# GNN stack on one core: one unit of GpSimd's rows stored per body of the build and of the first attention pass, and destinations loaded as 96 + 5 rows

## The chip, the core and the metric

The kernel runs on one core of a Trainium2 chip. The metric is the device time of one execution in microseconds; the median of the runs is given. Engines are named as in the profile: PE is TensorE, DVE VectorE, ACT ScalarE, POOL GpSimd, SP SyncE, whose queue (SPq) issues DMAs. On this kernel times repeat within about 0.3%.

## What is computed

Four graph layers over 6250 nodes with 96 features and 200000 edges (`dst` is sorted), each followed by a residual and a normalization:

```python
x = _layernorm(x + _L0_gnn_ref(x, edge_index, ...))   # GAT, 4 heads: softmax over incoming edges, self loops
x = _layernorm(x + _L1_gnn_ref(x, ..., src, dst))     # graph convolution, degrees to the power -0.5
x = _layernorm(x + _L2_gnn_ref(x, edge_index, edge_attr_96, ...))  # attention with edge features
x = _layernorm(x + _L3_gnn_ref(x, edge_index, ...))   # two GCN convolutions
```

The first layer for each edge: `e = leaky_relu(a_src[src] + a_dst[dst])`, `exp` of it against a bound, `h[src]` times that, and a sum over the edges of a destination.

## The kernel before

Edges are taken in steps of 128, 1616 steps in all; 16 steps (four groups of four) are a body, so an attention pass has 101 bodies. A pass needs for each edge a row of a projected node table. The first pass (`body0` on DVE) reads rows that POOL has gathered ahead of time: eight indirect DMAs of 128 rows each (L640) fill one half of `kept_rows`, which is a unit. There are 202 units, two to a body of the pass, and two halves of the buffer. When a unit's gathers have landed, SP stores it in the DRAM tensor `fetch` (`keep_unit`, L441); POOL may fill that half again once the store has landed (`kept`). Later SP loads four times 128 rows of 400 numbers from `fetch` for each body (`load_rows`, L492), each as soon as DVE has finished with that group (`msgs`).

The program's stages, each in its own order on each engine:

- Setup, to about 129 us. SP loads the destinations (L394, 101 rows of 2048 numbers), x, the tail of x, weights and vectors in this order in one queue. DVE finds from the destinations which node block each step belongs to (L1188 on). POOL gathers the steps' sources and destinations. The node table is projected (L1209 on, `project(0)`) and stored. Sources and offsets are turned by PE and copied by DVE into `src_s`, `drel_s`, `lo_s`, `hi_s` (L1259).
- Sort. DVE makes keys of all edges (`make_keys`, L1336) from a second load of source and destination (L433 to L435, released by `ready("sort")`) and sorts them (`sort_keys`). `list_tables` finds the tiles; POOL gathers 34 tiles of sorted keys (`gather_step_keys`, L629), for which DVE waits at L1468.
- Build. 68 bodies of four chunks. For a chunk DVE makes two sets of one-hots (`build_hot`, L1494), PE multiplies them, ACT copies the result (L971) into a ring of four, and SP stores the chunk (`store_chunk`, L469) in `alist`. SP's queue is strictly in order: a chunk behind a `keep_unit` waits until that unit is gathered.
- First attention pass, 101 bodies (`body0`; its first DVE instruction in a group is L1555).
- Three list passes over `alist`, with the second attention pass between them. The change touches none of this.

POOL's program is one list: iotas, then units 0 to 31, the key gathers, then units 32 to 201, each waiting for the half it fills. SP's list decides when a unit is stored: 28 ahead of the sorted keys, 4 behind them, 4 ahead of the build, 44 in the build (none behind the first body of three, one behind each of the other two), which makes 80 (`KEPT_AHEAD`), and 122 in the pass, one behind each body's loads and two behind each fourth.

Of the kernel before, what the change touches and what calls it, by code (L numbers as in the profile page):

```python
# [32 lines left out]
TILE_ROWS = TILES // 16  # L33

# [35 lines left out]
KEPT_SORT, KEPT_KEYS, KEPT_LISTS = 28, 4, 4  # L70
KEPT_BUILD = LBODIES // 3 * 2
KEYS_AFTER = KEPT_SORT + KEPT_KEYS
KEPT_AHEAD = KEYS_AFTER + KEPT_LISTS + KEPT_BUILD
# [44 lines left out]
assert KEPT % 2 == 0 and KEPT_AHEAD % 2 == 0 and KEPT_BUILD % 2 == 0 and 2 * ITERS == KEPT and KEPT_AHEAD + (ITERS - 1) // 8 * 10 >= 2 * ITERS - 2  # L118
# [4 lines left out]
def gnn_stack(nc, ins, out):  # L123
    with ExitStack() as ctx:
# [268 lines left out]
        def _(sp):  # L393
            sp.dma_start(tmp[0:TILE_ROWS, 0:16 * P // D + 1, :].rearrange("p a b -> p (a b)")[:, 0:16 * P].bitcast(I32),  # L394
                         ins["dst"].rearrange("(p t) -> p t", p=TILE_ROWS)).then_inc(s_load_dst, 16)
# [75 lines left out]
            for n in range(KEYS_AFTER, KEYS_AFTER + KEPT_LISTS):  # L471
                keep_unit(n, n % 2)

# [4 lines left out]
            with sp.Fori(0, KEPT_BUILD // 2, 1) as i:  # L478
                for part in range(3):
                    store_body(sp.snap(i * 3 + part))  # L480
                    if part:
                        keep_unit(sp.snap(i + (KEYS_AFTER + KEPT_LISTS) // 2), part - 1)
            for n in range(KEPT_BUILD // 2 * 3 * RING, LBODIES * RING):
                store_chunk(n % RING, n)
# [18 lines left out]
            rounds = (ITERS - 1) // 8  # L503
            with sp.Fori(0, rounds, 1) as k:
                unit = 0
                for b in range(8):
                    load_body(sp.snap(k * 8 + (b + 1)))
                    for _ in range(2 if b % 4 == 3 else 1):
                        keep_unit(sp.snap(k * 5 + (KEPT_AHEAD // 2 + unit // 2)), unit % 2)
                        unit += 1  # L510
            for i in range(rounds * 8 + 1, ITERS):
                load_body(i)
                for n in range(KEPT_AHEAD + rounds * 10 + (i - rounds * 8 - 1), KEPT if i == ITERS - 1 else KEPT_AHEAD + rounds * 10 + (i - rounds * 8)):
                    if n < KEPT:
                        keep_unit(n, n % 2)
# [65 lines left out]
        def _(pool):  # L581
# [37 lines left out]
            pool.wait_ge(s_ready, READY["pass0"])  # L619
            g.iota(pcol, [[P, LCOLS]], base=0, channel_multiplier=1, allow_small_or_imprecise_dtypes=True).then_inc(s_const, 1)  # L620
            g.iota(v49, [[NB, NV]], base=NB, channel_multiplier=0, allow_small_or_imprecise_dtypes=True).then_inc(s_const, 1)
            for a, b in ((0, MORE_AT), (MORE_AT, LS)):
                g.iota(step_row[:, a:b], [[1, b - a]], base=0, channel_multiplier=0, allow_small_or_imprecise_dtypes=True).then_inc(s_const, 1)
# [8 lines left out]
            pool.wait_ge(s_table, TABLE_STORED[0])  # L632
            for n in range(KEPT):
                if n == KEYS_AFTER:
                    gather_step_keys()
# [429 lines left out]
        def _(dve):  # L1065
# [119 lines left out]
            dve.wait_ge(s_load_dst, 16)  # L1185
# [76 lines left out]
            for q in range(GROUPS):  # L1262
                make_onehots(q, q * GROUP)
            dve.wait_ge(s_wrap, 64)
# [233 lines left out]
            def build_chunk(r, i, last=False):  # L1498
# [3 lines left out]
                if not last or r < 2:  # L1502
                    at = i * (RING * CH) + (r + 2) * CH
                    build_hot(r, at if last else dve.snap(at))

            chain(v.memset(sort_src[:, (SB - 1) * P:], 0))
            chain(v.memset(sort_dst[:, (SB - 1) * P:], NO_NODE))
            dve.wait_ge(s_table, TABLE_STORED[0])
            ready("sort")
            make_signs()  # L1510
# [316 lines left out]
```

## Time and profile before

| | us |
|---|---|
| median of 3 runs | 6747.24 (6730.69 to 6751.63) |
| the profiled execution | 6731.0 |
| its span, first to last instruction | 6729.2 |
| PE busy | 5007.4 (74%) |
| DVE busy | 4695.4 (70%) |
| POOL busy | 3602.0 (54%) |
| ACT busy | 2263.4 (34%) |

Busy shares are means over stages with different limits. "Idle before" is the idle time of an engine ahead of an instruction, with what ended it; for POOL "issue" stands for the time in which it issues the next gather.

### The profile page before, as it was taken

How to read it: one execution, taken by the hardware profiler on the slowest of the kernel's cores; microseconds unless marked ns; L12 is line 12 of the kernel's file. 1: busy time of each engine (PE TensorE's matmuls, PEld its weight loads, DVE VectorE, ACT ScalarE, POOL GpSimd, SP SyncE). 2: the span in 40 equal slices, each digit the busy share in tenths (PEclk: the TensorE clock that was granted, in tenths of full speed). 3: DMA queues.
4: the chain of work that ended last, by engine and by line, in shares of the span. 5: the costliest groups of instructions: out<-in, count | busy, mean ns of one | idle time of the engine just before them, and what ended most of it. 6: DMA issues, size and time to landing. Idle time of an engine off the chain costs nothing.

```text
span 6729.2 us, 154648 instructions
## 1 busy us (share of the span) xinstructions
PE 5007.4 (74%) x41308; PEld 4289.7 (64%) x41309; DVE 4695.4 (70%) x13823; ACT 2263.4 (34%) x4082; POOL 3602.0 (54%) x3313
## 2 busy tenths in 40 slices
PE   2111555677888888399978888888888868998997
PEld 1111444567777777377767777777777757776776
DVE  5886788887888887866566666666666666665665
ACT  1000677754444454200044444444444431001000
POOL 3887888867777777000037777777777740000000
PEclk8555667665555555599989999999999978998998
DMA  3222667654444444288824444444444436885886
GB/s 69 59 60 57 242 240 260 255 165 141 139 137 140 139 137 135 64 268 267 261 84 118 118 117 118 118 118 118 118 118 117 118 84 210 268 268 172 267 268 205
DMA packets 758633, 1069.19 MB, mean 159 GB/s; under 512 B 346583, under 2 KB 488567, under 8 KB 758457
## 3 DMA queue, kind: packets, MB, share of 16 engines
q1 hardware_dynamic: 627358, 822.60, 37.8%
q0 software_dynamic: 131200, 245.76, 15.1%
q8 instruction: 26, 0.43, 0.0%
q14 instruction: 49, 0.40, 0.0%
HBM read 831.94 MB, written 235.96 MB: 159 GB/s over the span
## 4 chain that ended last, share of the span: by engine, by line
POOL 47%; PE 26%; issue 14%; DVE 10%; SPq 1%; ACT 1%; DMA 1%; DVEq 0%; POOLq 0%; ACTq 0%
POOL kept_rows L640 24%; POOL gath L650 23%; PE ps L851 14%; PE ps L869 10%; DVE qp L1355 2%; DVE qp L1356 2%; PE ps L679 1%; PE ps L752 1%; PE ps L668 1%; POOL tab L629 0%; SPq L399 0%; DVE tab L1655 0%; DVE tmp L1150 0%; DVE node L1154 0%; DVE node L1147 0%
## 5 line engine op out<-in xcount | busy, mean ns | idle before, releaser
L640 POOL DMA_INDIRECT kept_rows<-table,src_s x1616 | 1994.5, 1234 | 537.0 <-issue 511.5
L650 POOL DMA_INDIRECT gath<-table,src_s x1616 | 1537.9, 952 | 546.8 <-issue 492.5
L726 PE MATMUL ps<-msg,onehot_f 128*128 128x101 f32 (+1 forms) x6464 | 1296.5, 364 | 41.9 <-DVE msg L1535 20.8
L726 PEld LDWEIGHTS ps<-msg,onehot_f 128*128 128x128 f32 x6464 | 1152.8, 268 | 112.8 <-DVE msg L1535 95.2
L851 PE MATMUL ps<-qp,tab 128*128 128x288 bf16 x6120 | 844.0, 287 | 141.4 <-DVEq L1079 141.4
L960 ACT ACTIVATE onehot_f<-onehot 128x512 f32<-128x512 bf16 x808 | 888.6, 1100 | 0.0
L1620 DVE TENSOR_REDUCE msg<-ps 128x96 f32<-128x288 f32 x1473 | 664.4, 451 | 304.6 <-issue 163.3
L1108 DVE TENSOR_TENSOR acc<-acc,ps 128x101 f32 (+1 forms) x3232 | 824.1, 255 | 39.6
L851 PEld LDWEIGHTS ps<-qp,tab 128*128 128x128 bf16 x6120 | 600.3, 98 | 295.3 <-issue 142.1
L964 ACT ACTIVATE msg<-logit 128x16 f32<-128x16 f32 (+1 forms) x808 | 179.7, 222 | 1796.0 <-DVE logit L1737 1125.1
L700 PE MATMUL ps<-ident_bf,onehot 128*128 128x128 bf16 x3232 | 401.8, 264 | 493.5 <-DVE onehot L1087 472.1
L1723 DVE TENSOR_TENSOR tab<-gath,ps 128x384 f32<-128x384 f32 x404 | 223.8, 554 | 779.6 <-DMA gath<-table,src_s 772.1
L789 PE MATMUL ps<-gath,onehot_f 128*128 128x128 bf16 x4352 | 432.5, 272 | 307.7 <-DVE gath L1494 174.1
L971 ACT ACTIVATE tmp<-ps 128x512 bf16<-128x512 f32 x1088 | 555.1, 620 | 184.0 <-DMA alist<-tmp 145.5
L1624 DVE TENSOR_TENSOR acc<-acc,msg 128x96 f32 x1473 | 379.9, 258 | 324.7 <-DVE msg L1620 322.0
L869 PE MATMUL ps<-qp,tab 128*128 x4224 | 606.0, 287 | 0.0
L789 PEld LDWEIGHTS ps<-gath,onehot_f 128*128 128x128 bf16 x4352 | 357.3, 122 | 382.9 <-DVE gath L1494 222.5
L700 PEld LDWEIGHTS ps<-ident_bf,onehot 128*128 128x128 bf16 x3232 | 232.7, 114 | 547.5 <-DVE onehot L1087 523.7
L954 ACT ACTIVATE onehot_t<-ps 128x512 bf16<-128x512 bf16 x808 | 501.9, 621 | 16.3 <-PE ps L700 15.4
L745 PE MATMUL ps<-we,tab 97*128 97x96 f32 x3232 | 477.6, 294 | 22.0 <-ACT tab L978 1.4
L869 PEld LDWEIGHTS ps<-qp,tab 128*128 128x128 bf16 x4224 | 414.3, 98 | 105.4
L745 PEld LDWEIGHTS ps<-we,tab 97*128 97x128 f32 x3232 | 425.8, 205 | 75.7 <-ACT tab L978 75.3
(268 smaller groups left out, 6760.0 us busy)
## 6 DMA issues: line engine op xcount, KB each, us to landing
tab<-alist SPq DMA_DIRECT2D x612, 320.0 KB, 3.1
alist<-tmp SPq DMA_DIRECT2D x272, 512.0 KB, 3.6
tab<-alist SPq DMA_DIRECT2D x528, 256.0 KB, 3.2
fetch<-kept_rows SPq DMA_DIRECT2D x202, 400.0 KB
gath<-fetch SPq DMA_DIRECT2D x404, 200.0 KB
eattr<-in_edge_attr SPq DMA_DIRECT2D x1616, 48.0 KB
onehot_f<-alist SPq DMA_DIRECT2D x153, 288.0 KB, 3.0
onehot_f<-alist SPq DMA_DIRECT2D x132, 256.0 KB, 3.1
```

The costliest lines, as they stand in the source:

```text
L640: pool.indirect_dma_start(kept_rows[:, n % 2, t, :], None, table[0], bass.IndirectOffsetOnAxis(ap=src_s[:, s:s + 1], axis=0)).then_inc(gat ...
L650: pool.indirect_dma_start(gath[:, q * GROUP + j, 0:2 * D], None, table[1], bass.IndirectOffsetOnAxis(ap=src_s[:, s:s + 1], axis=0)).then_i ...
L700: m = nc.tensor.transpose(ps[:, 0, :].bitcast(BF16)[:, t * P:t * P + P], onehot[:, q, t // 2, :, t % 2], ident_bf[:, :])
L726: m = mm(ps[:, 6 + q % 2, t * PITCH:t * PITCH + width], onehot_f[:, q, t, :], source(t), start=True, stop=True)
L745: m = mm(ps[:, 4 + q % 2, t * D:(t + 1) * D], eattr_t[:, q % 2, t, :], we[:, :], start=True, stop=True)
L789: m = mm(ps[:, j, t * P:(t + 1) * P], hot_lo[:, r % 2, u, :, h], hot_d[:, r % 2, u, :, h], start=True, stop=True)
L851: m = mm(ps[:, half, 0:3 * D].rearrange("p (n c) -> p n c", n=3), stream[u][:, hi - u * UNIT_PAIRS, :], qp[:, :, hi * PITCH:hi * PITCH + D ...
L869: m = mm(ps[:, j, 0:3 * D].rearrange("p (n c) -> p n c", n=3), stream[u][:, UNIT_PAIRS + n * LG + t, :], qp[:, :, bass.ds(at[n * LG + t], ...
L960: nc.scalar.activation(onehot_f[:, q, :, :].rearrange("p (u h) d -> p u d h", h=2), onehot[:, q, :, :, :], ACT.Copy).then_inc(onehot_f_rea ...
L971: nc.scalar.activation(made[:, r, j * 4 * P:(j + 1) * 4 * P], ps[:, j, :], ACT.Copy).then_inc(bank_free[j], 1)
L1108: a = v.tensor_tensor(acc[:, bass.ds(w[t], width)], acc[:, bass.ds(w[t], width)], ps[:, 6 + q % 2, t * PITCH:t * PITCH + width], ALU.add)
L1620: v.tensor_reduce(three[:, side, :], ps[:, j, 0:3 * D].rearrange("p (n c) -> p c n", n=3), AX, ALU.add).then_inc(bank_free[j], 1)
```

## The change

Four things. SP loads the destinations in two transfers, rows 0 to 95 and rows 96 to 100. The second load of the edges is released earlier (`ready("sort")` stands behind the first one-hots instead of behind the self terms, with the two memsets that it needs). POOL starts its units when the sources are in `src_s`, and runs the four iotas behind unit 3; the key gathers stand behind unit 33 instead of 31. And SP's list stores 30 units ahead of the sorted keys, 4 behind them, none ahead of the build, one behind each of the 68 bodies of the build (102 in all) and one ahead of the loads of each body of the pass (100).

```diff
@@ -31,6 +31,9 @@
 TILE_ROWS = TILES // 16
+DST_PARTS = ((0, TILE_ROWS // 16 * 16), (TILE_ROWS // 16 * 16, TILE_ROWS))
+IOTAS_AFTER = 4
+SOURCES = 2 + -(-NSC // 4)
 
@@ -67,10 +70,10 @@
 KEY_ONE = 0x3C000000
-KEPT_SORT, KEPT_KEYS, KEPT_LISTS = 28, 4, 4
-KEPT_BUILD = LBODIES // 3 * 2
+KEPT_SORT, KEPT_KEYS = 30, 4
+KEPT_BUILD = LBODIES
 KEYS_AFTER = KEPT_SORT + KEPT_KEYS
-KEPT_AHEAD = KEYS_AFTER + KEPT_LISTS + KEPT_BUILD
+KEPT_AHEAD = KEYS_AFTER + KEPT_BUILD
 MISS = 128.0
@@ -391,8 +394,10 @@
         def _(sp):
-            sp.dma_start(tmp[0:TILE_ROWS, 0:16 * P // D + 1, :].rearrange("p a b -> p (a b)")[:, 0:16 * P].bitcast(I32),
-                         ins["dst"].rearrange("(p t) -> p t", p=TILE_ROWS)).then_inc(s_load_dst, 16)
+            dst_rows = ins["dst"].rearrange("(p t) -> p t", p=TILE_ROWS)
+            for a, b in DST_PARTS:
+                sp.dma_start(tmp[a:b, 0:16 * P // D + 1, :].rearrange("p a b -> p (a b)")[:, 0:16 * P].bitcast(I32),
+                             dst_rows[a:b, :]).then_inc(s_load_dst, 16)
             xv = ins["x"][0:(NB - 1) * P, :].rearrange("(w p) c -> p w c", p=P)
@@ -468,20 +473,14 @@
 
-            for n in range(KEYS_AFTER, KEYS_AFTER + KEPT_LISTS):
-                keep_unit(n, n % 2)
-
             def store_body(i):
 
-            with sp.Fori(0, KEPT_BUILD // 2, 1) as i:
-                for part in range(3):
-                    store_body(sp.snap(i * 3 + part))
-                    if part:
-                        keep_unit(sp.snap(i + (KEYS_AFTER + KEPT_LISTS) // 2), part - 1)
-            for n in range(KEPT_BUILD // 2 * 3 * RING, LBODIES * RING):
-                store_chunk(n % RING, n)
+            with sp.Fori(0, LBODIES // 2, 1) as i:
+                for part in range(2):
+                    store_body(sp.snap(i * 2 + part))
+                    keep_unit(sp.snap(i + KEYS_AFTER // 2), part)
             for r in range(RING):
@@ -500,19 +499,10 @@
                 load_rows(q, 0)
-            rounds = (ITERS - 1) // 8
-            with sp.Fori(0, rounds, 1) as k:
-                unit = 0
-                for b in range(8):
-                    load_body(sp.snap(k * 8 + (b + 1)))
-                    for _ in range(2 if b % 4 == 3 else 1):
-                        keep_unit(sp.snap(k * 5 + (KEPT_AHEAD // 2 + unit // 2)), unit % 2)
-                        unit += 1
-            for i in range(rounds * 8 + 1, ITERS):
-                load_body(i)
-                for n in range(KEPT_AHEAD + rounds * 10 + (i - rounds * 8 - 1), KEPT if i == ITERS - 1 else KEPT_AHEAD + rounds * 10 + (i - rounds * 8)):
-                    if n < KEPT:
-                        keep_unit(n, n % 2)
+            with sp.Fori(0, ITERS // 2, 1) as k:
+                for half in range(2):
+                    keep_unit(sp.snap(k + KEPT_AHEAD // 2), half)
+                    load_body(sp.snap(k * 2 + (1 + half)))
 
@@ -616,11 +606,12 @@
 
-            pool.wait_ge(s_ready, READY["pass0"])
-            g.iota(pcol, [[P, LCOLS]], base=0, channel_multiplier=1, allow_small_or_imprecise_dtypes=True).then_inc(s_const, 1)
-            g.iota(v49, [[NB, NV]], base=NB, channel_multiplier=0, allow_small_or_imprecise_dtypes=True).then_inc(s_const, 1)
-            for a, b in ((0, MORE_AT), (MORE_AT, LS)):
-                g.iota(step_row[:, a:b], [[1, b - a]], base=0, channel_multiplier=0, allow_small_or_imprecise_dtypes=True).then_inc(s_const, 1)
+            def number_steps():
+                pool.wait_ge(s_ready, READY["pass0"])
+                g.iota(pcol, [[P, LCOLS]], base=0, channel_multiplier=1, allow_small_or_imprecise_dtypes=True).then_inc(s_const, 1)
+                g.iota(v49, [[NB, NV]], base=NB, channel_multiplier=0, allow_small_or_imprecise_dtypes=True).then_inc(s_const, 1)
+                for a, b in ((0, MORE_AT), (MORE_AT, LS)):
+                    g.iota(step_row[:, a:b], [[1, b - a]], base=0, channel_multiplier=0, allow_small_or_imprecise_dtypes=True).then_inc(s_const, 1)
 
@@ -629,8 +620,10 @@
 
-            pool.wait_ge(s_table, TABLE_STORED[0])
+            pool.wait_ge(s_setup_dve, SOURCES)
             for n in range(KEPT):
+                if n == IOTAS_AFTER:
+                    number_steps()
                 if n == KEYS_AFTER:
@@ -1182,7 +1175,7 @@
             dve.wait_ge(s_const, 10)
-            dve.wait_ge(s_load_dst, 16)
+            dve.wait_ge(s_load_dst, 16 * len(DST_PARTS))
             R = TILE_ROWS
@@ -1261,6 +1254,9 @@
                 make_onehots(q, q * GROUP)
+            chain(v.memset(sort_src[:, (SB - 1) * P:], 0))
+            chain(v.memset(sort_dst[:, (SB - 1) * P:], NO_NODE))
+            ready("sort")
             dve.wait_ge(s_wrap, 64)
@@ -1503,11 +1499,8 @@
 
-            chain(v.memset(sort_src[:, (SB - 1) * P:], 0))
-            chain(v.memset(sort_dst[:, (SB - 1) * P:], NO_NODE))
+            make_signs()
             dve.wait_ge(s_table, TABLE_STORED[0])
-            ready("sort")
-            make_signs()
             make_keys()
@@ -1787,8 +1780,8 @@
 READY = {n: i + 1 for i, n in enumerate(
-    ["tiles", "project0", "gmax", "widest", "far", "step_src", "step_lo", "step_hi", "self", "pass0",
-     "sort", "sorted", "pmax", "step_tiles", "step_rows", "list_keys", "listed", "roots", *_norm("n0"), *_norm("n1"),
+    ["tiles", "project0", "gmax", "widest", "far", "step_src", "step_lo", "step_hi", "sort", "self", "pass0",
+     "sorted", "pmax", "step_tiles", "step_rows", "list_keys", "listed", "roots", *_norm("n0"), *_norm("n1"),
      *_parts("h1"), "list1", *_norm("n2"),
```

SP at the end of the build's loop and the start of the pass, before. `alist<-tmp` is a chunk's store, `fetch<-kept_rows` a unit's, `gath<-fetch` one of a body's four loads:

```order
L469 DMA alist<-tmp 128x2048
L441 ISA
L441 DMA fetch<-kept_rows 128x2x400
L478 REGISTER_ALU
L478 COMPARE_AND_BRANCH
L469 DMA alist<-tmp 128x2048 x8
L492 DMA gath<-fetch 128x400 x4
L504 UNCONDITIONAL_BRANCH
L504 ISA
L491 ISA
L492 ISA
L492 DMA gath<-fetch 128x400
```

The same place with the change:

```order
L474 DMA alist<-tmp 128x2048
L446 ISA
L446 DMA fetch<-kept_rows 128x2x400
L480 REGISTER_ALU
L480 COMPARE_AND_BRANCH
L491 DMA gath<-fetch 128x400 x4
L502 UNCONDITIONAL_BRANCH
L502 ISA
L446 ISA
L446 DMA fetch<-kept_rows 128x2x400
L496 ISA
L490 ISA
```

The last two bodies no longer stand without a unit, and in the pass the store of a unit stands ahead of the body's loads instead of behind them.

POOL from its branch on `far` to the gathers of the list passes' keys, before (one row for gathers that follow each other):

```order
L620 ISA
L620 IOTA onehot_f 128x34
L621 IOTA onehot_f 128x51
L623 IOTA tab 128x2560
L623 IOTA tab 128x1792
L640 DMA kept_rows<-table,src_s 128x100 x256
L629 DMA tab<-key_dram,onehot_f 128x129 x34
L640 DMA kept_rows<-table,src_s 128x100 x1360
```

and with the change:

```order
L633 DMA kept_rows<-table,src_s 128x100 x32
L611 ISA
L611 IOTA onehot_f 128x34
L612 IOTA onehot_f 128x51
L614 IOTA tab 128x2560
L614 IOTA tab 128x1792
L633 DMA kept_rows<-table,src_s 128x100 x240
L620 DMA tab<-key_dram,onehot_f 128x129 x34
L633 DMA kept_rows<-table,src_s 128x100 x1344
```

Four units (32 gathers) stand ahead of the iotas, and 272 gathers instead of 256 ahead of the keys.

## Rows read from the trace of the kernel before

**Rows 1.** The page's chain that ended last, by line, share of the span.
```profile
POOL kept_rows L640 24%; POOL gath L650 23%; PE ps L851 14%; PE ps L869 10%; DVE qp L1355 2%; DVE qp L1356 2%; PE ps L679 1%; PE ps L752 1%; PE ps L668 1%; POOL tab L629 0%; SPq L399 0%; DVE tab L1655 0%; DVE tmp L1150 0%; DVE node L1154 0%; DVE node L1147 0%
```

**Rows 2.** Windows: length, busy us (instructions) by engine, granted clock, DMA share, GB/s.
```profile
657.97:1404.98 747.01, 434.15 (x4365) 358.38 (x4365) 620.33 (x545) 556.03 (x1090) 627.28 (x387) 0.69 0.67 244
1404.98:2729.61 1324.63, 1073.70 (x7993) 974.81 (x7993) 1082.49 (x5191) 658.53 (x1202) 976.62 (x961) 0.55 0.48 137
2729.61:6729.20 3999.59, 3385.06 (x27986) 2855.14 (x27986) 2507.49 (x7417) 1018.23 (x1755) 1542.28 (x1617) 0.92 0.56 166
```

**Rows 3.** Windows of the start of the program, same columns.
```profile
3.00:10.00 7.00, 0.00 (x0) 0.00 (x0) 0.00 (x0) 0.00 (x0) 1.10 (x6) 1.00 0.06 27
10.00:18.50 8.50, 0.00 (x0) 0.00 (x0) 0.00 (x0) 0.00 (x0) 0.00 (x0) 1.00 0.93 279
18.50:36.50 18.00, 0.00 (x0) 0.00 (x0) 0.00 (x0) 0.00 (x0) 0.00 (x0) 1.00 0.06 26
```

**Rows 4.** Timeline, start: start us, us, engine, line, what [idle before <- releaser].
```profile
9.57 31.43 SPq L399 DMA_DIRECT2D xres<-in_x  x1
...
36.65 2.29 DVE L1188 TENSOR_REDUCE node<-tmp 101x16 f32<-101x2048 int32 x1 [36.53 <-DMA tmp<-in_dst]
...
58.59 0.25 DVE L1209 TENSOR_TENSOR eattr<-w,vecs 96x96 f32<-96x96 f32 x1 [13.63 <-DMA vecs<-in_L_gnn_b]
```

**Rows 5.** Timeline of DVE at the end of the setup.
```profile
110.57 0.84 DVE L1259 CAST src_s<-ps 128x512 int32<-128x512 f32 x2 [0.16 <-PE ps L689]
...
138.21 1.03 DVE L1336 TENSOR_SCALAR tab<-tmp 128x1664 int32<-128x1664 int32 x1 [5.00 <-DMA tmp<-in_dst]
```

**Rows 6.** Timeline of POOL, and DVE behind it, to the key gathers.
```profile
129.14 3.85 POOL L623 IOTA tab<- 128x2560 f32 x2
133.17 1.19 POOL L640 DMA_INDIRECT kept_rows<-table,src_s  x1 [0.18 <-issue]
...
584.76 0.94 POOL L629 DMA_INDIRECT tab<-key_dram,onehot_f  x1 [4.32 <-issue]
...
628.70 0.17 DVE L1468 TENSOR_SCALAR onehot_f<-tab 128x14 int32<-128x14 int32 x1 [45.03 <-DMA tab<-key_dram,onehot_f]
```

**Rows 7.** Timeline of SP's queue and DVE at the build's start.
```profile
656.88 34.80 SPq L441 DMA_DIRECT2D fetch<-kept_rows  x4
...
698.74 1.23 DVE L1494 TENSOR_TENSOR onehot_f<-iota,tab 128x2048 bf16<-128x2048 bf16 x1 [24.77 <-PE ps L789]
```

**Rows 8.** Timeline of the build: SP's stores of two units, POOL, DVE.
```profile
975.75 0.38 SPq L441 DMA_DIRECT2D fetch<-kept_rows  x1
...
1003.30 1.97 POOL L640 DMA_INDIRECT kept_rows<-table,src_s  x1 [0.30 <-issue]
...
1006.95 0.38 SPq L441 DMA_DIRECT2D fetch<-kept_rows  x1
...
1010.11 0.94 POOL L640 DMA_INDIRECT kept_rows<-table,src_s  x1 [0.30 <-issue]
...
1013.97 1.23 DVE L1494 TENSOR_TENSOR onehot_f<-iota,tab 128x2048 bf16<-128x2048 bf16 x1 [3.85 <-PE ps L789]
...
1016.36 1.96 POOL L640 DMA_INDIRECT kept_rows<-table,src_s  x1 [0.30 <-issue]
```

**Rows 9.** Gathers of the build (700 to 1380), count, busy, mean ns, idle before.
```profile
L640 POOL DMA_INDIRECT kept_rows<-table,src_s x344 | 575.4, 1673 | 106.9 <-issue 106.9
```

**Rows 10.** The pass: groups from 1440 to 2740, and starts of bodies.
```profile
L640 POOL DMA_INDIRECT kept_rows<-table,src_s x950 | 964.3, 1015 | 307.8 <-issue 304.8 <-DMA fetch<-kept_rows 3.0
...
L1555 DVE TENSOR_REDUCE dvals<-ps 128x32 f32<-128x96 f32 x393 | 98.7, 251 | 202.3 <-DMA gath<-fetch 183.7 <-issue 17.8
...
1421.42 0.26 DVE L1555 TENSOR_REDUCE dvals<-ps 128x32 f32<-128x96 f32 x1 [0.81 <-DVE tab L1588]
...
2065.16 0.26 DVE L1555 TENSOR_REDUCE dvals<-ps 128x32 f32<-128x96 f32 x1 [0.20 <-issue]
...
2076.49 0.26 DVE L1555 TENSOR_REDUCE dvals<-ps 128x32 f32<-128x96 f32 x1 [0.20 <-issue]
```

More of the change, by code:

```diff
@@ L116 @@
 LTURNS = [(k, c, min(c + 8, LCOLS)) for k in range(2) for c in range(0, LCOLS, 8)]
-assert KEPT % 2 == 0 and KEPT_AHEAD % 2 == 0 and KEPT_BUILD % 2 == 0 and 2 * ITERS == KEPT and KEPT_AHEAD + (ITERS - 1) // 8 * 10 >= 2 * ITERS - 2
+assert KEYS_AFTER % 2 == 0 and LBODIES % 2 == 0 and ITERS % 2 == 1 and 2 * ITERS == KEPT == KEPT_AHEAD + ITERS - 1
 assert LISTS[-1][0] * P * P <= EDGES and MORE_LISTS % 2 == 0 and MORE_LISTS < W_LISTS and LIST_GROUPS < W_ROW and PAIRS < 4095
```

## The prediction, on record before the changed kernel was run

> **What bounds the kernel now.** I read the chain of waits first. GpSimd (POOL) holds the end of the program for most of its first 2.7 ms: the gathers of `kept_rows` at L640 are the largest item of the chain [rows 1]. So I cut the span at the start of the build's first hot instruction, of the first attention pass and of that pass's last body [rows 2]. The build takes 747.0 us, the first hundred bodies of the pass 1324.6 us, and the last stretch, 3999.6 us, is not touched. In the build VectorE (DVE) is busy 620.3 us, 545 hot instructions of 1.14 us, so a body of eight needs 9.1 us. The build has 68 bodies and takes 11.0 us for each.
>
> Two rows tell how POOL stands there. The mean of one gather in the build is 1673 ns, 0.31 us of issue behind it [rows 9]; in the pass it is 1015 ns and 0.32 [rows 10]. The timeline shows why: a gather that starts while DVE runs a hot instruction takes 1.97 us (long), one in a pause of DVE 0.94 (short) [rows 8]. With the 0.30 of issue a long one costs 2.27, a short one 1.25. Two hot instructions go by for each long one.
>
> In the pass a group of `dvals` (L1555) waits 183.7 us in all for rows from `fetch`, 393 groups being 98.25 bodies in that 1300 us window [rows 10]. Without that wait a body takes (1300 - 183.7) / 98.25 = 11.36 us; two starts in a fed stretch lie 11.33 apart. With it: 13.24. POOL sets that: 1.25 units for a body, 8 x 1.337 us = 10.7 us each, make 13.4.
>
> **Part 1, destinations as 96 + 5 rows.** Before, one transfer of 101 rows keeps the DMA engines at a share of 0.06, one in sixteen, at 26 GB/s [rows 3], and DVE's first reduce waits for it until 36.65 [rows 4]. In between, the load of x's tail (L399) holds SP's queue from 9.57 to 41.00, 4.4 us past that landing; every weight and vector is queued behind it, and the projection starts at 58.59 with L1209. Afterwards 786 KB move at x's rate, 279 GB/s, in 2.8 us, and 41 KB at 26 GB/s in 1.6; the reduce starts near 8. That is not what counts; the queue is. x's share then starts when x is issued, near 10.3, and the tail returns 4.4 us on, at 14.7 instead of 41.0: **26.3 us**. Bounds: 31.4 if the tail isn't held at all (9.6), 22.5 if it waits for all of x (18.5). The gathers of the step's sources (26 x 1.25 us on POOL) start near 17 and end near 50, behind the projection, which would end near 67; were that cover gone they would cost nothing until 17 us later.
>
> No row shows 96 rows of 8 KB spread over engines; x with 128 rows is the nearest (share 0.93), the 101 rows themselves the other end, where nothing is gained. By the Trainium skill (DMA: Bandwidth & Descriptors, section Why a DMA increments its semaphore by 16 and not by 1) a transfer uses the largest number of engines up to 16 that divides its outer size: 101 gives 1, 96 gives 16, the remaining 5 five. By that the sum would be the same 26.3 us, and the trace agrees for the 101.
>
> **Part 2, sort loads and POOL's start.** `ready("sort")` moves ahead of the self terms. Now DVE waits 5.00 us for the sort's edges before 138.21, its signs being done [rows 5]. They land about 9 us sooner, so the wait goes: **5.0 us** more. The sort starts 31.3 us sooner, and so does the end of what DVE needs for the key gathers: 584.8 - 31.3 = 553.
>
> POOL starts its units at 133.17 now [rows 6]. It will start when the sources are in `src_s`, 111.4 - 26.3 = 85. But it has 34 units ahead of the key gathers instead of 32, plus 4.3 us for the iotas, now behind unit 3. Its 32 units took 447 us (133.17 to 580.4, 4.32 ahead of 584.76); two more cost 20 (in pauses of DVE) to 28. It ends at 85 + 447 + 4 + 20 to 28 = 556 to 564; I take 559, near the lower end, since DVE pauses more in the setup than in the sort. So POOL, not DVE, releases the key gathers: 584.76 becomes 559, and all behind it comes **26 us** sooner: DVE's next at 628.70 [rows 6], the build at 632 instead of 658.
>
> **Part 3, the build.** Removed: the four units that SP stores ahead of it, which held its queue for 34.8 us and DVE for 24.8 [rows 7]. Added: 68 units instead of 44, one behind each body. What does a body cost with one unit? The stall at every second unit now is the model. A unit's last gather starts at 1003.30 and ends at 1005.27, SP stores it at 1006.95, the chunks behind it in SP's queue go out, ScalarE, TensorE and then DVE resume, DVE at 1013.97 after a pause of 3.85 us [rows 8]. The next unit has three long and five short gathers and ends with the one from 1016.36, at 1018.32: 3 x 2.27 + 5 x 1.25 = **13.05 us**. With a unit in every body each body has this pause, 13.05 - 9.1 = 3.95 us, as long as the present one, so the pattern fits itself. Bounds: four long and four short give 14.1, two and six 12.0. Against now: 31.2 us for two units and three bodies, 11 long and 5 short (975.75 to 1006.95).
>
> The time: POOL fills two units by 640, then idles until SP has stored body 0 and unit 34 (645: 9.1 us of hot instructions and some 4 through TensorE, ScalarE and SP) and that has landed: 648. From there 66 units: the first under an unpaused DVE, 8 x 2.27 = 18.2, then 65 x 13.05 = 848, the last 1 us less: 1513. Landing, store and the first row loads, 1.7 + 0.9 + 2.7 us, put the pass's start at **1519** instead of 1404.98. The build takes 887 us instead of 747: **+140**.
>
> **Part 4, the pass.** 100 units in 100 bodies. POOL needs 10.7 us for each, DVE 11.36: DVE becomes the bound. The first body with its extra instruction takes 16.4 (1404.98 to 1421.42 now [rows 10]), then 99 x 11.36 = 1124.6: 1141.0 instead of 1324.6, **-183.6**. SP stores a unit ahead of each body's loads; behind that wait are the four row loads, for which DVE waits. Unit 102 is gathered 12 us after unit 101, body 1 wants its rows 14 us after body 0: covered by 2 us at first, then 0.66 us more with each body. At the end unit 201 is stored a body before the last one needs it.
>
> **Sum.** -26 + 140 - 184 = -70; with the pieces of a few us that I left out at the build's start (chunks held behind the first two stores) I take **-66**. Against the profiled execution, 6731.0 us: 6665. The median of the runs, 6747, lies 16 above that execution; on its footing the result is **6680**. About 0.3% (20 us) is what a measurement of this kernel can tell from no change.
>
> **Rivals.**
> A. *As above*, a body of 12.5 to 13.6: 6629 to 6701, 6665 at 13.05. Chance 0.68.
> B. *Four long gathers in each body* (14.1 us), if DVE resumes just ahead of a gather instead of just behind one. For it: the mean of 1673 ns is above the 1648 of 11 in 16, as if one pause in four saved nothing. Against: in the cycle shown DVE resumes 8.70 us after a unit's last gather, 0.1 behind the start of a short one. 66 x 1.05 = 69 us: 6749, no change. Chance 0.12.
> C. *Slower: the pause breaks up.* If SP's one store for a body makes DVE pause after each chunk instead of once, a gather can be held in each chunk by the first instruction and the next one in part by the second: 4 x (2.27 + 1.76) = 16.1 us, 66 x 3.05 = +201, 6881. It decides from 14.06 on (14.4 for a measurable loss). For it: eight instructions of a body could each hold one. Against: four chunks are ready when SP comes free, and a pause of 3.85 in one piece is what the rows show. Chance 0.07.
> By the Trainium skill (SBUF — State Buffer, section SBUF: two separate sides) GpSimd and VectorE share a port pair as an exclusive lock, held for the whole instruction, and a starved gather can't write its descriptors. By that every hot instruction may hold a gather, which is case C; the present trace agrees with the lock (1.97 against 0.94), not with eight holds.
> D. *The pass stays bound by POOL.* If an unpaused DVE lifts a gather from 1.337 to 1.5 us, a body takes 12.0: +63, 6743, no change. Against: the same cost shows now, three quarters of the time being unpaused. Chance 0.07.
> E. *The 96 rows don't spread.* The setup's 26.3 us are lost, the rest stays: 6706, still faster. Chance 0.06.
>
> Faster 0.75, same 0.17, slower 0.08 (C, and a little of B). The range takes in B and D above and, below, the 12.5 of the build (-36), or 31.4 of the setup (-5) with the runs lying at the profiled execution instead of 16 above it: 6630 to 6750. A alone: 6640 to 6715.
>
> **What would show it.** DVE's first reduce near 8 us and L1209 near 32; the wait of 5.00 gone; the key gathers at 559; in the build SP's stores 13.05 us apart with one pause of DVE of near 4 in each; the pass with 11.4 us a body and hardly a wait of `dvals` for `fetch`, POOL waiting for `kept` instead. Wrong if the stores in the build are 14 or more apart, or if the pass keeps waits for `fetch`.

## The result, and the profile with the change

The change makes the kernel faster, but by less than the 0.3% that the prediction took as what a measurement can tell from no change: 6722.81 us median (6711.35 to 6736.97, 19 runs) against 6746.44 (6726.63 to 6752.86, 19 runs). The ratio is 0.9975 [0.9966, 0.9983], which is 17 us; the medians lie 24 us apart. The forecast was 66. In a second set of runs beside before it gave 6730.06 against 6758.65, 0.9954 [0.9939, 0.9970], the medians 29 us apart. Ratios and intervals below are against the runs of before in the same set.

The profiled execution of the change has a span of 6735.2 us, at the slow end of its runs, that of before lay at the fast end. So the stages are compared and not the spans. Windows of the change, cut as in [rows 2], with the same columns:

```profile
640.18:1558.53 918.35, 490.02 (x4373) 380.71 (x4373) 624.68 (x546) 546.80 (x1092) 744.87 (x537) 0.61 0.61 216
1558.53:2720.07 1161.54, 1070.41 (x7988) 965.21 (x7985) 1088.60 (x5192) 656.35 (x1200) 815.33 (x796) 0.56 0.52 141
2720.07:6735.20 4015.13, 3402.24 (x27986) 2873.91 (x27986) 2509.72 (x7417) 1019.48 (x1755) 1550.13 (x1617) 0.91 0.58 166
```

| us | before | forecast | change | change again |
|---|---|---|---|---|
| start of the build | 657.97 | 632 | 640.18 | 634.14 |
| build | 747.0 | 887 | 918.4 | 914.5 |
| pass | 1324.6 | 1141 | 1161.5 | 1165.6 |
| what the change doesn't touch | 3999.6 | 3999.6 | 4015.1 | 4016.6 |

The last line is larger than in [rows 2]. It holds the second attention pass, 2042.5 us in the profile of before and 2050.0 to 2055.6 in every other profile made here, of the old order too; I take most of these 15 us for a quick execution of before, which is not shown. In all three profiles with the old order of stores (before, and e1 and e11 below) the whole stretch takes 3999.6 or 3999.7 us, in the fourteen others 4007.6 to 4020.6. Against a cause in the order speaks that the short part is not the same one (in e1 and e11 it is what follows the second attention pass), and that all three executions lie 14 to 16 us under the median of their kernel. It stays open.

The start, which answers to [rows 3, 4]: windows (same columns), SP's load of x's tail, DVE's first reduce and the projection's first row.

```profile
3.00:5.00 2.00, 0.00 (x0) 0.00 (x0) 0.00 (x0) 0.00 (x0) 1.10 (x6) 1.00 1.08 284
```

```profile
2.79 8.38 SPq L404 DMA_DIRECT2D xres<-in_x  x1
...
7.25 2.29 DVE L1181 TENSOR_REDUCE node<-tmp 101x16 f32<-101x2048 int32 x1 [7.12 <-DMA tmp<-in_dst]
...
33.04 0.25 DVE L1202 TENSOR_TENSOR eattr<-w,vecs 96x96 f32<-96x96 f32 x1 [17.49 <-DMA vecs<-in_L_gnn_b]
...
88.51 0.84 DVE L1252 CAST src_s<-ps 128x512 int32<-128x512 f32 x2 [0.16 <-PE ps L682]
...
110.86 1.03 DVE L1332 TENSOR_SCALAR tab<-tmp 128x1664 int32<-128x1664 int32 x1
```

The 96 rows spread: 284 GB/s where 27 stood. SP's queue is free at 11.17 instead of 41.00, the reduce starts at 7.25. The 5.00 us ahead of `make_keys` are gone [rows 5]. POOL, to the key gathers, which answers to [rows 6], and DVE behind it:

```profile
89.65 1.19 POOL L633 DMA_INDIRECT kept_rows<-table,src_s  x1 [14.76 <-DVE src_s L1252]
...
101.15 5.05 POOL L633 DMA_INDIRECT kept_rows<-table,src_s  x1 [0.30 <-issue]
...
567.17 0.94 POOL L620 DMA_INDIRECT tab<-key_dram,onehot_f  x1 [0.30 <-issue]
```

```profile
100.33 5.06 DVE L1307 TENSOR_TENSOR acc<-tab,acc 128x4704 f32<-128x4704 f32 x1 [0.49 <-ACT acc L938]
...
611.09 0.18 DVE L1464 TENSOR_SCALAR onehot_f<-tab 128x14 int32<-128x14 int32 x1 [52.75 <-DMA tab<-key_dram,onehot_f]
```

POOL issues right up to the key gathers (0.30 of issue before the first), so it is the releaser, as forecast. The build's start, where [rows 7] had SP and DVE held by four units. POOL, then DVE's last hot instruction and its next:

```profile
647.06 1.97 POOL L633 DMA_INDIRECT kept_rows<-table,src_s  x1 [0.30 <-issue]
656.10 28.13 POOL L633 DMA_INDIRECT kept_rows<-table,src_s  x1 [7.07 <-DMA fetch<-kept_rows]
684.53 0.95 POOL L633 DMA_INDIRECT kept_rows<-table,src_s  x1 [0.31 <-issue]
```

```profile
682.19 1.22 DVE L1490 TENSOR_TENSOR gath<-iota,tab 128x2048 bf16<-128x2048 bf16 x1
702.16 1.23 DVE L1490 TENSOR_TENSOR onehot_f<-iota,tab 128x2048 bf16<-128x2048 bf16 x1 [18.75 <-PE ps L782]
```

Here is what no step had. POOL waits 7.07 us for its half, then one gather takes 28.13 us. Such a gather is called held below. It ends at 684.23, 0.82 us behind DVE's last instruction: it got through only when DVE stopped, and DVE stopped because SP, waiting for this very unit from 670.57 on, stored no more chunks. SP's stores of the first delayed unit, of two in the middle, and of the last in the build, and a cycle of POOL and DVE there, which answer to [rows 8]:

```profile
694.71 0.38 SPq L446 DMA_DIRECT2D fetch<-kept_rows  x1
...
1014.46 0.38 SPq L446 DMA_DIRECT2D fetch<-kept_rows  x1
...
1027.53 0.38 SPq L446 DMA_DIRECT2D fetch<-kept_rows  x1
...
1554.37 0.38 SPq L446 DMA_DIRECT2D fetch<-kept_rows  x1
```

```profile
1008.51 1.96 POOL L633 DMA_INDIRECT kept_rows<-table,src_s  x1 [0.31 <-issue]
...
1015.32 1.96 POOL L633 DMA_INDIRECT kept_rows<-table,src_s  x1 [0.30 <-issue]
1017.59 0.95 POOL L633 DMA_INDIRECT kept_rows<-table,src_s  x1 [0.30 <-issue]
...
1008.43 1.23 DVE L1490 TENSOR_TENSOR onehot_f<-iota,tab 128x2048 bf16<-128x2048 bf16 x1 [4.92 <-PE ps L782]
...
1021.44 1.22 DVE L1490 TENSOR_TENSOR onehot_f<-iota,tab 128x2048 bf16<-128x2048 bf16 x1 [3.84 <-issue]
```

(1554.37 - 694.71) / 65 = 13.22 us for a body, one pause of DVE in each. The groups that answer to [rows 9] (700 to 1540) and [rows 10] (1600 to 2700):

```profile
L633 POOL DMA_INDIRECT kept_rows<-table,src_s x505 | 683.7, 1354 | 157.1 <-issue 157.1
```

```profile
L633 POOL DMA_INDIRECT kept_rows<-table,src_s x769 | 784.6, 1020 | 316.8 <-issue 217.6 <-DMA fetch<-kept_rows 99.2
```

```profile
L1548 DVE TENSOR_REDUCE dvals<-ps 128x32 f32<-128x96 f32 x380 | 96.2, 253 | 32.8 <-issue 31.7
```

In the pass no wait of `dvals` for `fetch` is left, and POOL waits 99.2 us for `kept`. The page's chain says the same, against [rows 1]: `kept_rows` holds 17% of the span instead of 24%, and DVE's rows of the pass stand in it now.

```profile
POOL gath L643 23%; POOL kept_rows L633 17%; PE ps L844 14%; PE ps L862 10%; DVE acc L1101 4%; DVEq L377 2%; PE ps L672 2%; DVE logit L1553 1%; DVE logit L1566 1%; DVE dvals L1548 1%; DVE msg L1528 1%; DVE onehot L1080 1%; DVE logit L1557 1%; PE ps L661 1%; DVE logit L1561 1%
```

### The profile page after: what moved, and what is told of

It is laid out like the page before. It is cut to its first block, busy times and chain, and to the rows that moved or that the text cites. A ratio compares the mean times of both kernels' runs of the same rounds, so it can differ in the third digit from the quotient of the medians.

```text
span 6735.2 us, 154823 instructions
## 1 busy us (share of the span) xinstructions
PE 5083.6 (75%) x41308; PEld 4327.4 (64%) x41309; DVE 4709.3 (70%) x13823; ACT 2253.5 (33%) x4082; POOL 3583.4 (53%) x3313
## 4 chain that ended last, share of the span: by engine, by line
POOL 40%; PE 26%; issue 16%; DVE 14%; DVEq 3%; DMA 1%; ACT 0%; SPq 0%; POOLq 0%; ACTq 0%
POOL gath L643 23%; POOL kept_rows L633 17%; PE ps L844 14%; PE ps L862 10%; DVE acc L1101 4%; DVEq L377 2%; PE ps L672 2%; DVE logit L1553 1%; DVE logit L1566 1%; DVE dvals L1548 1%; DVE msg L1528 1%; DVE onehot L1080 1%; DVE logit L1557 1%; PE ps L661 1%; DVE logit L1561 1%
## 5 line engine op out<-in xcount | busy, mean ns | idle before, releaser
L633 POOL DMA_INDIRECT kept_rows<-table,src_s x1616 | 1968.0, 1218 | 603.8 <-issue 482.8
L782 PE MATMUL ps<-gath,onehot_f 128*128 128x128 bf16 x4352 | 487.5, 289 | 418.6 <-ACT tmp L964 318.2
L782 PEld LDWEIGHTS ps<-gath,onehot_f 128*128 128x128 bf16 x4352 | 378.9, 127 | 527.1 <-issue 343.7
L1490 DVE TENSOR_TENSOR onehot_f<-iota,tab 128x2048 bf16<-128x2048 bf16 x272 | 330.8, 1216 | 280.6 <-PE ps L782 248.7
```

The source lines that it names most:

```text
L633: pool.indirect_dma_start(kept_rows[:, n % 2, t, :], None, table[0], bass.IndirectOffsetOnAxis(ap=src_s[:, s:s + 1], axis=0)).then_inc(gat ...
L782: m = mm(ps[:, j, t * P:(t + 1) * P], hot_lo[:, r % 2, u, :, h], hot_d[:, r % 2, u, :, h], start=True, stop=True)
```

## The experiments

**The change in two halves.** The first has the new loads and SP's old list of stores, the second the new list with the destinations in one transfer, the sort's loads and POOL's start as before.

```diff
 # e1: KEPT_SORT, KEPT_KEYS, KEPT_LISTS = 28, 4, 4; the build's and the pass's loops of before
 # e2:
-DST_PARTS = ((0, TILE_ROWS // 16 * 16), (TILE_ROWS // 16 * 16, TILE_ROWS))
+DST_PARTS = ((0, TILE_ROWS),)
-IOTAS_AFTER = 4
+IOTAS_AFTER = 0
```

> The change with SP's old list of stores (28 units, 4, 4, 44 in the build, 122 in the pass); the setup stays new. Theory 1: the new schedule itself gained next to nothing (build +171, pass -163 us in the traces), because of one gather of 28 us at the build's start and a pass body of 11.57 us. Then this kernel keeps the setup's gain alone, 18 to 25 us under the kernel before: 6720 to 6730, like the change. Theory 2: the schedule is where the gain is, the setup is hidden behind POOL: then this kernel is at 6740 to 6750.

> The new schedule of stores with the old setup: destinations in one transfer, the sort's loads released behind the self terms, POOL's iotas ahead of its first unit. Theory 1: within 10 us of the kernel before, 6735 to 6755, with the long gather again where POOL's first gather behind its idle time meets VectorE's unbroken hot instructions. Theory 2: 20 us under the kernel before, 6725.

e1: 6715.94 us, 0.9959 [0.9947, 0.9971]. e2: 6765.86 us, 1.0031 [1.0019, 1.0042], more than either theory had for it. The new loads win, the new order of stores alone loses 0.3%. e1's build takes 744.6 us and its pass 1329.2, about as before; e2 has 905.6 and 1165.3. So the order alone costs 159 us in the build and gives back 159 in the pass (e2 against before); beside the new loads it costs 170 to 174 and gives back 164 to 168. Nothing is left of it there, and it costs at the start: two more units stand ahead of the key gathers. POOL comes to them at 599.20 in e2, 14 us later than before, and at 567.17 and 560.62 in the two profiles of the change where e1, with the old list, has 552.40.

**No idle time at the build's start.** Units 34 and 35 are stored ahead of the build, none behind its last two bodies:

```diff
+            for n in range(KEYS_AFTER, KEYS_AFTER + KEPT_LISTS):   # KEPT_LISTS = 2
+                keep_unit(n, n % 2)
-            with sp.Fori(0, LBODIES // 2, 1) as i:
+            with sp.Fori(0, KEPT_BUILD // 2, 1) as i:               # KEPT_BUILD = LBODIES - 2
```

> The change, but units 34 and 35 are stored ahead of the build and the last two bodies have none. Theory 1 (the idle of POOL at the build's start and the gather of 28 us behind it cost what the forecast lacks): no gather over 7 us in the build, 25 to 35 us under the change, 6690 to 6700. Theory 3 (a held gather of some 28 us comes with the unbroken hot instructions and not with the idle time ahead of it): a long gather elsewhere, within 10 us of the change.

6715.82 us, 0.9956 [0.9941, 0.9971]; the build takes 898.1 instead of 918.4 and 914.5. POOL's gathers, 633 to 1531, wait for nothing but issue, and none takes more than 1.97 us there:

```profile
L638 POOL DMA_INDIRECT kept_rows<-table,src_s x547 | 729.3, 1333 | 169.9 <-issue 169.9
```

So the idle time and the held gather together cost the build 16 to 20 us. The whole gained less than the 25 to 35 us expected: the median is 7 us under that of the change in its first set, and the ratio hardly differs from that of its second set (0.9954).

**Fewer units in the build.** Two of each 16 bodies have none: 60 there, 108 in the pass.

> 60 units in the build (two of sixteen bodies without one, evenly) and 108 in the pass instead of 68 and 100. POOL waits 99 us for kept in 1100 us of the changed kernel's pass, and eight units there take 86 us of it; in the build a body without a unit costs 9.1 instead of 13.2 us and the others keep theirs, or, where POOL bounds the whole, a unit less saves 10 us. Theory 1: 60 to 80 us under the change, 6645 to 6665, less 25 where the long gather stays. Rival: moving units is neutral, as POOL's sum of work is the same; then within 10 us of the change.

6682.43 us, 0.9904 [0.9888, 0.9919]: faster than both kernels, by 40 us against the change, as expected where the gather is held still, which it is (28.12 us). The build falls by 75 to 843.0, the pass grows by 17 to 1178.2. A unit costs 9.4 us of the build, where POOL bounds it (75 for eight), and 2.1 of the pass, where POOL had 99 us of slack. With 108 units that is used up (`dvals` waits 30.2 us for `fetch`).

**Both edits.**

> The change with units 34 and 35 stored ahead of the build, none behind the last two bodies, and two of each sixteen bodies left without a unit: 58 units in the build, 108 in the pass. If the two earlier edits act on different things (the held gather at the build's start; the number of units in a build that GpSimd bounds), their gains add. Two units ahead took 20 us off the build and 60 units took 75, so 843 - 20 = 823 for the build, 1178 for the pass, the whole near 0.988 of before, 6660 us, with no gather of 28 us. Rival: with 58 units the build's end, not GpSimd, bounds, or the pass takes the time back because it starts sooner with the same units: then it is within 8 us of the version with 60 units, 0.990.

6668.05 us, 0.9881 [0.9864, 0.9897]: the ratio is the expected one, the median 14 us less than e4's where 22 were expected. No gather was held, yet the build took 840.9, 2 us less than e4's. Why the two edits don't add there I haven't settled.

**Far fewer units.** One in every second body of the build, 36 there and 132 in the pass.

> The change with only 36 units in the build, one behind every second body (one behind each of the last four), and 132 in the pass (four for each three bodies). It asks two things. First the balance: if a unit costs 13.2 us where GpSimd bounds the build, 24 fewer than in the version of 60 take it to DVE's own 68 x 9.1 = 620 plus the pauses, about 690 us, and the pass, GpSimd's 132 x 10.7 = 1412, grows by 235: some 80 us slower than with 60, 1.001 to 1.004 of before. Second the held gather: GpSimd now idles ahead of most units while DVE runs hot instructions without a pause. If a gather is held until DVE pauses whenever GpSimd was idle before it, nearly each unit's first gather takes 5 us or more, some 20 of them over 20 us. If it is the point within a hot instruction at which it starts (0.02 to 0.03 us behind the start of one), only those with that offset do and the others take 1.97; and if the 28 us belong to the start of the build alone, none does.

6730.60 us, 0.9973 [0.9963, 0.9983], where 1.001 to 1.004 was expected. The build takes 658.5 us, not 690, the pass 1418.1, bound by POOL. Of the numbers of units in the build that were tried (36, 44, 58, 60, 66 and 68) those near 60 are best. POOL didn't idle ahead of units, as I had thought, since a unit of long gathers takes as long as two bodies of DVE (8 x 2.27 = 18.2); only the start's first gather was held, for 46.20 us behind 11.70 of idle.

**Hot instructions in halves.**

```diff
-                    o = v.tensor_tensor(ring[:, r % 2, :, :, :], mid(iota2..., CH // 2), pairs, ALU.is_equal)
+                    for u in range(0, CH // 2, CH // 4):
+                        o = v.tensor_tensor(ring[:, r % 2, u:u + CH // 4, :, :], mid(iota2..., CH // 4),
+                                            pairs[:, u:u + CH // 4, :, :], ALU.is_equal)
```

> The change with each hot instruction cut in two of half the columns, 2176 instead of 1088 of them in the build. If the held gather of 28.13 us and the 1.97 us of the long ones come from the length of one VectorE instruction (a gather gets through at the boundary of one), long gathers shorten to about 1.4 us and none is held for more than a few us: the build loses the 26 us at its start and up to 3 x 0.5 us in each body, and pays about 0.06 us more for each added instruction where DVE bounds (GpSimd bounds it, so most of that is hidden): the build at 850 to 890 instead of 918. Rival: a gather needs a pause of DVE and boundaries between instructions don't count: long gathers stay near 2 us or grow, the gather of 28 us stays or grows, the build at 918 or more.

6541.80 us, 0.9703 [0.9668, 0.9737]. The build gains 198 us where 28 to 68 were expected. POOL's gathers of its build and DVE's hot instructions, 700 to 1280:

```profile
L633 POOL DMA_INDIRECT kept_rows<-table,src_s x458 | 434.7, 949 | 146.9 <-issue 146.9
L1491 DVE TENSOR_TENSOR onehot_f<-iota,tab 128x1024 bf16<-128x1024 bf16 x457 | 301.8, 699 | 28.7 <-PE ps L782 28.5
```

The mean gather is 949 ns instead of 1354: no long ones are left, with DVE running nearly without a pause (28.7 us of idle). A unit takes 10.0 us, DVE's body too (16 halves, 0.625 apart instead of 0.602), and the build 720.6. The first gather is held still, 30.18 us behind 11.96 of idle: halves cure the long gathers and not the held one. The starts show how they do it: of the gathers from 720 to 1270 nearly all start within 0.02 us of the start of a half and take 0.94 or 0.95, the four that start 0.02 to 0.11 behind it take 1.40 to 1.47; with whole instructions a start 0.07 behind makes 1.97. Why the starts fall level with the halves was not examined.

**Where the held gather comes from.** In the first three profiles that have it, it starts 0.02 or 0.03 us behind the start of a hot instruction, most of those that take 1.97 us 0.07 behind. To test that offset, e8 puts six `pool.sem_inc(s_shift, 1)` ahead of the gather. e9 is e6 with an idle time in the middle of the build, where DVE doesn't pause; e15 has a shorter one.

```diff
+                if n == KEYS_AFTER + 14:
+                    pool.wait_ge(hot, 112)      # e15: 109
```

> The change with six increments of an unused semaphore on GpSimd between the wait of unit 36 and its first gather, which moves that gather by some tenths of a us against DVE's hot instructions. If the hold hangs on the offset from a hot instruction's start, this gather takes about 2 us and SP stores unit 36 about 26 us sooner, the run some 10 to 25 us faster. If it hangs on GpSimd having been idle, the gather takes about 28 us again.

> The version with 36 units, in which DVE runs its hot instructions from 717 to 1274 us without a pause, and in which GpSimd also waits, ahead of unit 48 (near 900 us), until DVE has made chunk 112: some 10 us of idle in the middle of the build. If a gather is held because GpSimd was idle for long before it, unit 48's first gather takes tens of us, until SP's queue has starved DVE. If the hold belongs to the start of the build alone, it takes 1.97 or less and nothing pauses.

> The version with 36 units in which GpSimd waits ahead of unit 48 for chunk 109 instead of 112: about 4.5 us of idle instead of 11.3. Gathers behind up to 3.0 us of idle weren't held so far, those behind 5.5 us or more were. If the hold sets in only behind 5 us, unit 48's first gather takes 2 us or less here; if every wait for another engine or a DMA that is longer than a us or two brings it, it takes 20 us or more.

e8: 6732.92 us, 0.9978 [0.9966, 0.9990], no faster. Its gather starts 0.94 behind a hot instruction and takes 27.21 us, so the offset is not it:

```profile
657.53 27.21 POOL L637 DMA_INDIRECT kept_rows<-table,src_s  x1 [7.99 <-issue]
```

e9: 6748.74 us, 0.9989 [0.9977, 1.0001], its build 17 us longer than e6's. POOL, then DVE:

```profile
909.11 25.05 POOL L655 DMA_INDIRECT kept_rows<-table,src_s  x1 [11.29 <-DVE gath L1512]
934.46 0.95 POOL L655 DMA_INDIRECT kept_rows<-table,src_s  x1 [0.30 <-issue]
```

```profile
952.00 1.22 DVE L1512 TENSOR_TENSOR onehot_f<-iota,tab 128x2048 bf16<-128x2048 bf16 x1 [18.66 <-PE ps L804]
```

The unit that in e6 started with a gather of 1.97 at this place now starts with one of 25.05. e15 (6750.34 us, one run) has it too:

```profile
904.02 31.86 POOL L655 DMA_INDIRECT kept_rows<-table,src_s  x1 [5.61 <-DVE gath L1512]
```

So idle time brings the hold, wherever it stands, and waits for a DMA and for DVE both do. How short an idle time still brings it is not settled: e15's came out as 5.61 us and not the 4.5 meant, and nothing between 3.0 and 5.5 us was seen in a build.

**Halves and no idle.** e10 is e3 with halved instructions.

> Halved hot instructions together with units 34 and 35 stored ahead of the build and none behind the last two bodies. If the two act apart, the held gather of 30 us goes with the idle time ahead of it and the last units are stored in the pass: 20 to 28 us below the version with halves alone, 6515 to 6522 us, 0.966 of before. Rival: with short gathers the build is bounded by DVE and SP, the held gather's 12 us of starved DVE is all there is to win: 6530.

6517.83 us, 0.9643 [0.9629, 0.9656]: the best kernel of the study. Its median is 24 us below that of halves alone, as expected, though the four runs of e7 spread over 48 us (6526.20 to 6573.94); between the two profiles it is 18. Its build takes 696.9 us instead of 720.6:

```profile
640.31:1337.23 696.92, 468.16 (x4365) 388.19 (x4365) 680.09 (x1089) 553.93 (x1090) 520.12 (x548) 0.64 0.81 286
```

DVE is busy 680 of 697 us; POOL bounds the build no longer.

**Halves in the kernel before.**

> The kernel before with halved hot instructions and nothing else. The build has 44 units and 68 bodies; DVE needs 68 x 9.65 = 656 us for it plus some 25 at its start, 685 to 700 instead of 747; the pass keeps its 1325, since it is bound by the 122 units. That makes 6680 to 6700, 0.991 to 0.994 of before, and the change would be worth 140 us on top of halved instructions where it is worth 17 without. Rival: if the halves act mostly through the units of the build being cheaper, before gains as much as the change did (180 us), 6570.

6831.71 us, 1.0109 [1.0093, 1.0124]: slower, where both theories expected a gain. Its build takes 824.9 us. Rows of POOL and DVE:

```profile
735.20 39.83 POOL L640 DMA_INDIRECT kept_rows<-table,src_s  x1 [8.33 <-DMA fetch<-kept_rows]
...
842.04 39.82 POOL L640 DMA_INDIRECT kept_rows<-table,src_s  x1 [8.34 <-DMA fetch<-kept_rows]
...
1162.66 39.66 POOL L640 DMA_INDIRECT kept_rows<-table,src_s  x1 [6.09 <-DMA fetch<-kept_rows]
```

```profile
792.79 1.34 DVE L1495 TENSOR_TENSOR onehot_f<-iota,tab 128x1024 bf16<-128x1024 bf16 x2 [18.58 <-PE ps L789]
```

With short gathers POOL is done early with the two units of three bodies, idles 5.5 to 8.6 us for `kept`, and its next gather is held, seven times in this build. The order with a unit in each body keeps POOL from idling: 0.9703 with halves, where the old order gives 1.0109. So the change, worth 0.25% by itself in the first set, is worth 4% beside halves.

**The change again.**

> The change once more, unaltered. If the gather of 28 us is fixed by the program, it is there again at 28.1, and the build takes 915 to 920 us. The stretch behind the first pass, which no edit touches, lies between 3999 and 4020 us from one execution to another; a value near 4000 here would say that the 15 us of difference between the two first profiles is scatter.

The gather of 28.13 us is there again, the build takes 914.5:

```profile
650.06 28.13 POOL L633 DMA_INDIRECT kept_rows<-table,src_s  x1 [9.34 <-DMA fetch<-kept_rows]
```

The build's start is 6.0 us sooner than in the first profile; the untouched stretch, 4016.6, did not come back to 4000.

**Why a body of the pass takes 11.57 us.** e13 leaves out four of the eight gathers of each unit in the pass; e14 stores the unit behind the loads.

> The change with only four of the eight gathers of each unit in the pass, the other four left out (the pass then reads older rows in their place). If it is the gathers running beside DVE that make a body of the pass 11.57 us instead of 11.36, a body falls to about 11.45 or less and DVE's busy time in a body from 10.89 to 10.85: 10 us or more in all. If the gathers have no part in it, a body stays at 11.5 to 11.6.

> The change with the pass's unit stored behind a body's four loads instead of ahead of them (one more unit is stored ahead of the first loads, so that no body lacks its rows). If the store ahead of the loads delays them, a body falls from 11.57 towards 11.36: up to 20 us. If DVE is the bound and the loads are in time anyway, a body stays within 0.05 us and the whole within 5 us.

e13: 6722.39 us, 0.9951 [0.9935, 0.9967]; a body takes 11.49 (mean of the spacing of `dvals` times four, 1600 to 2680; 11.58 by the same count for the change, 11.36 for before where no wait for `fetch` stands ahead), DVE's busy time is the same. e14: 6720.13 us, 0.9953 [0.9932, 0.9974]; 11.52. The gathers beside DVE may make 0.09 of the 0.22, the store ahead of the loads 0.06, both near what one execution of the change differs from another (11.58 and 11.63). The rest stays open. The idle time with "issue" ahead of `dvals`, 31.7 us in 95 bodies where [rows 10] had 17.8 in 98, is where it shows: I take it that the old stalls let PE and ACT get ahead and so covered it, which was not tested.

## Why the prediction was wrong

**The step that failed** is "the first under an unpaused DVE, 8 x 2.27 = 18.2", and with it the 887 us of the build. This unit's gathers ran from 656.10 to 692.97 (28.13, then seven short ones), 36.9 us, 19 more. I had priced its gathers at that of gathers that follow each other under DVE; the row of idle before it, which the prediction itself named ("then idles until"), made the first one another thing. Nothing in the trace of before shows that, since POOL never waits there ahead of a gather while DVE runs hot instructions. That the idle time is the cause is shown by e3, where it is gone and the hold with it, and by e9 and e15, where a new idle time brings a new hold.

The second miss is the size of a body of the pass, 11.36 against 11.57, 99 times: 20.8 us. It was read from a pass whose stalls I took away in the sum; why a body takes longer is not shown. It weighs as much as the held gather. The third is small: 13.22 for a body of the build instead of 13.05, 65 times, 11 us; the mean gather of 1354 ns is that of 3.2 long ones in eight.

**Setup.** The reduce (7.25), the wait of 5.00, L1202 (33.04) and POOL as the releaser of the key gathers came as forecast. The build's start came 17.8 us sooner in one profile and 23.8 in the other, for 26. `src_s` is 22 us sooner in the one and 29 in the other, for 26.3. From POOL's first gather to the key gathers it is 478 us in both, for 474; one gather of them took 5.05 us beside DVE's L1307 of 5.06, which now runs while POOL gathers. The new loads hold the gain that is left: e1 alone is at 0.9959.

By the Trainium skill (DMA: Bandwidth & Descriptors, section Why a DMA increments its semaphore by 16 and not by 1) 96 rows use all 16 engines; the trace agrees, a share of 1.08 against 0.06.

**The sum.** Mean of the two profiles of the change: -21 for the start, +169.5 for the build, -161 for the pass: -12, where -66 was forecast and -17 measured by the ratio, -24 by the medians (-29 in the second set). The direction of each term was right; the two large ones nearly cancel, so that misses of 30 and 20 us, a fifth of the one term and an eighth of the other, took three quarters of the gain.

**The rivals.** B (14.1 for a body) is out at 13.22, C too: one pause of 3.84 to 4.92 in each body. D is out, POOL waiting 99.2 us in the pass; E by 284 GB/s. But C's ground, that a gather can be held by more than one instruction, was near the truth in another place: at the start of the build once, not in each body. By the Trainium skill (SBUF — State Buffer, section SBUF: two separate sides), when a VectorE operation with two SBUF inputs meets a GpSimd one that reads SBUF, the one that starts first has the shared port pair for its whole instruction, and the other waits. The trace agrees for the long gathers, which take 1.97 beside whole instructions and 1.40 to 1.47 beside halves when they start just behind one. It agrees also for the gather of 5.05 us beside L1307, ahead of which POOL had only 0.30 us of issue. By that rule alone a gather would wait for one instruction, 1.22 us, then run; the held one sat through 24 of them, so here the measurement decides. That a starved gather can't write its descriptors, the Trainium skill says there of VectorE's two-port modes; no run here shows which part of a gather waits.

## What to carry to other kernels

Here the length of one VectorE instruction set how long a gather beside it took: try halves of a long VectorE instruction before moving work between stages, and take the new prices again, since the same halves made the old order slower. Count what an indirect DMA costs behind an idle time apart from what it costs in a stream, and give GpSimd an order of work that never leaves it idle beside an unbroken VectorE. A unit moved from one stage to another gains only the difference of its price in both (here 9.4 and 2.1 us near 60 units), so look for the count at which neither bounds. A price taken from a stage by subtracting its stalls (11.36) can be too low once the stalls are gone (11.57).

## What the hardware showed

A gather (indirect DMA issued by GpSimd) that followed 5.5 to 12.0 us of idle time while VectorE ran back-to-back hot instructions took 25 to 46 us, and ended 0.8 us after VectorE stopped. All 20 such cases did, in twelve profiles, with 1.14 us and with 0.60 us instructions alike. In the build none did behind 0.9 to 3.0 us of idle (0.94 to 1.87 us), and in the pass, where VectorE's instructions are shorter and it pauses, none behind 3.4 to 26.5 us (0.94 to 1.85 us). What in GpSimd does it, and how long VectorE's pause must be, stays open.

Two instructions of half the columns every 1.20 us leave a gather at 0.95 us, one of the whole every 1.14 makes it 1.97. The pair of halves costs VectorE 6% without gathers and 10% beside them, far less than it gives back here.
